# Value products of a group in two places of TensorE's step instead of three

## What was changed

The tuple gets another order; nothing else differs. The products with the first block of keys (`av0`) move from behind tiles 0 and 1 of the second scores to behind tiles 2 and 3 and the first scores `B0`, directly ahead of `av1`.

```diff
-STEP = ("B1", "p0", "av0", "p2", "B0", "av1", "p4", "max", "A1", "turn", "C", "p6", "project", "unit",
+STEP = ("B1", "p0", "p2", "B0", "av0", "av1", "p4", "max", "A1", "turn", "C", "p6", "project", "unit",
         "av3", "av2", "p8", "A0")
```

## The program it belongs to

```python
def reference(x, W_qkv, W_out, W_r, W_k, W_v, mu_r, mu_k):
    q, k, v = split(einsum('bti,oi->bto', x, W_qkv))      # 16 heads of 8
    q, k = rope(q), rope(k)
    scores = einsum('bhqd,bhkd->bhqk', q, k) / sqrt(8)
    attn = softmax(where(causal, scores, -inf))           # over keys
    o = einsum('bhqk,bhkd->bhqd', attn, v)
    x = layernorm(x + einsum('bti,oi->bto', o, W_out))
    x_prev = concatenate([zeros, x[:, :-1]], axis=1)
    xr, xk = mu_r * x + (1 - mu_r) * x_prev, mu_k * x + (1 - mu_k) * x_prev
    y = sigmoid(xr @ W_r.T) * (square(relu(xk @ W_k.T)) @ W_v.T)
    return layernorm(x + y)
```

## The kernel as it stood

| | |
|---|---|
| median of 3 runs | 404.25 us |
| profiled execution, its time / its span | 402.81 us / 401.1 us |
| busy: PE, DVE, ACT, POOL | 338.3 (84%), 309.4 (77%), 235.1 (59%), 164.5 (41%) us |
| second scores, PE, x512 | 86.5 us, mean 371 ns |
| value products, PE, x1024 | 88.6 us, mean 441 ns |
| exponentials, ACT, x320 | 173.4 us, mean 596 ns |

### Profiler output for the unedited kernel

How to read it: one execution, slowest core, us unless ns; L and a number is a source line. 1 busy time by engine, 2 the same in 40 slices (tenths; PEclk the granted TensorE clock), 3 DMA queues, 4 the chain that set the end, 5 groups by cost and what they waited for, 6 DMA issues and landing times.

```text
span 401.1 us, 8996 instructions
## 1 busy us (share of the span) xinstructions
PE 338.3 (84%) x3184; PEld 194.2 (48%) x3184; DVE 309.4 (77%) x486; ACT 235.1 (59%) x432; POOL 164.5 (41%) x284
## 2 busy tenths in 40 slices
PE   5569958399999999999999999999999996567810
PEld 2325534155555555655555555655654443345610
DVE  2728869378888888898888898898988534689974
ACT  2303330067777677777777767677767773666633
POOL 9515540033443343344334443443344331276734
PEclk9959985589999999999999999999999997699965
DMA  5788967422232233223222232233222000000007
GB/s 146 194 302 288 321 170 229 145 56 58 70 79 70 58 84 79 56 61 85 71 61 63 72 87 58 55 83 82 58 56 56 4 2 2 1 0 0 2 0 210
DMA packets 22666, 35.83 MB, mean 89 GB/s; under 512 B 5216, under 2 KB 11104, under 8 KB 22624
## 3 DMA queue, kind: packets, MB, share of 16 engines
q1 hardware_dynamic: 22624, 35.28, 31.2%
HBM read 22.15 MB, written 12.58 MB: 87 GB/s over the span
## 4 chain that ended last, share of the span: by engine, by line
PE 69%; DVE 8%; issue 6%; SPq 5%; DMA 5%; ACT 4%; DVEq 1%; POOL 0%; ACTq 0%; POOLq 0%
PE ps_av L421 20%; PE single L383 15%; PE pair L344 12%; PE pair L330 7%; PE pair L293 4%; DMA xt<-in_x_t 3%; PE single L445 2%; SPq L233 2%; PE single L430 2%; SPq L234 2%; PE single L372 2%; PE single L437 1%; DMA k_rows<-split 1%; DVE x L733 1%; PE single L489 1%
## 5 line engine op out<-in xcount | busy, mean ns | idle before, releaser
L546 ACT ACTIVATE probs<-single 128x512 f32<-128x512 f32 x320 | 173.4, 596 | 82.4 <-PE single L383 80.7
L649 DVE TENSOR_REDUCE nmax<-pair 128x8 f32<-128x1024 f32 (+2 forms) x160 | 190.6, 1221 | 35.8 <-PE pair L330 35.1
L886 POOL TENSOR_SCALAR_AFFINE_SELECT probs<-probs 128x512 f32<-128x512 f32 x128 | 79.7, 635 | 155.7 <-ACT probs L546 155.5
L383 PE MATMUL single<-qa,ka 64*128 64x384 f32 (+3 forms) x512 | 86.5, 371 | 7.8 <-DMA qa<-nmax_t 5.9
L421 PE MATMUL ps_av<-probs,vs 128*32 128x512 f32 (+3 forms) x1024 | 88.6, 441 | 0.1
L344 PE MATMUL pair<-ka,qa 62*128 62x512 f32 (+3 forms) x512 | 75.4, 360 | 7.1 <-DMA qa<-q_rows 4.9
L383 PEld LDWEIGHTS single<-qa,ka 64*128 64x128 f32 x512 | 47.3, 187 | 69.0 <-ACT probs L546 54.9
L330 PE MATMUL pair<-future,halves 64*128 64x256 bf16 (+1 forms) x640 | 60.4, 265 | 0.0
L344 PEld LDWEIGHTS pair<-ka,qa 62*128 62x128 f32 x512 | 46.5, 197 | 17.6 <-issue 9.5
L293 PE MATMUL pair<-xt,wqk_t 128*128 128x512 f32 x64 | 34.6, 692 | 12.5 <-DMA xt<-in_x_t 12.5
L856 POOL TENSOR_TENSOR rot<-rot_a,rot_b 128x512 f32<-128x512 f32 x16 | 22.7, 1419 | 23.6 <-DVE rot_b L641 19.3
(11 more groups left out here) (73 smaller groups left out, 304.8 us busy)
## 6 DMA issues: line engine op xcount, KB each, us to landing
ka<-k_rows SPq DMA_DIRECT2D x128, 64.0 KB, 2.6
qa<-q_rows SPq DMA_DIRECT2D x128, 64.0 KB, 2.7
q_rows<-split SPq DMA_DIRECT2D x8, 512.0 KB, 3.4
k_rows<-split SPq DMA_DIRECT2D x8, 512.0 KB, 3.1
xt<-in_x_t SPq DMA_DIRECT2D x8, 256.0 KB, 3.8
k_rows<-split SPq DMA_DIRECT2D x8, 256.0 KB, 3.8
out<-z_all SPq DMA_DIRECT2D x4, 512.0 KB, 4.4
qa<-nmax_t SPq DMA_DIRECT2D x64, 8.0 KB
```

What stands on the lines that cost most here:

```text
L383: return pe.matmul(bank_of("p2", n, t)[:, at:at + T - 128 * j], ka[rows, cc, tok + 128 * j:tok + 128 * j + 128], qa[rows, cc, tok + 128 * ...
L546: act.activation(probs[:, n % 2, t, :], bank_of("p2", n, t)[:, :], ACT.Exp, scale=SCALE).then_inc(S["exp_done"], 1)
L649: return dve.tensor_reduce(dst, src, AX.X, ALU.max, negate=True)
L886: pool.affine_select(out=view, in_=view, compare_op=ALU.is_ge, fill=0.0, base=0, pattern=[[0, view.shape[1]], [1, 128]], channel_multiplie ...
```

## Expected

TensorE was taken to bound the attention steps. Per step, 0.88 us of av0's columns less B0's 0.4 us earlier start gave about +0.45 us; over 31 steps +14 us on 404.25 made 418 us, range 411 to 423.

## Measured

Slower: a run takes 4.4% more time than it did.

The kernel takes 422.29 us, the median of 4 runs (419.62 to 423.09), against 403.78 us of the kernel before, measured beside it: a ratio of 1.0443, with a 95% interval of 1.0388 to 1.0499. The predicted time was 418 us with a range of 411 to 423. The change costs 18.5 us.

The account below looks back on a forecast made before the run.

Parts of the forecast that it names:

- TensorE bounds the steps and ScalarE has slack: Attention steps: TensorE is busy in nine tenths or more of nearly every slice, ScalarE idles 48.3 of 200 us.
- Three banks in rotation make tile 3 wait for the exponential of tile 0: Second scores: tile 3 takes tile 0's bank, and without av0 between, TensorE stands still for about 0.7 us.
- Nothing gives the stall back: Rest of the step: av0's masks are long done and later tiles keep their distances, so +0.45 us a step stays.
- The size of the stall: Each step: B0 starts 0.4 us sooner, but av0 behind it adds 0.88 us of columns; net about +0.45 us.
- The 0.05 us allowed from the end of the exponential to tile 3: Before tile 3: exponential 0 ends about 205.85, and tile 3 could start not before 205.9.
- the run of four exponentials: ScalarE, tiles 8, 9, 0, 1: begins at 204.15, lasts 2.27 us, so exponential 0 ends about 205.85.
- its 0.25 us: From tile 3 to B0: tile 3 not before 205.9, B0 near 206.15 instead of 206.56.
- Tile 2 was to start 0.34 us behind tile 0: Second scores without av0 between: tile 2 could start at 204.77 + 0.34 = 205.11, ahead of tile 3's wait.
- the case without a stall: Other side: exponential 0 early enough or stall absorbed, leaving 31 times 0.23 us saved, about 397 us; faster 0.06.
- One visit less to the value products: av0 joined to av1: saves leaving (some 0.12 us) and entering (0.11), about 0.23 us of TensorE's work a step.

## Review

### Why the prediction was right in direction and range, and short in size

The main cause of the loss: behind the change the products with the first block of keys (`av0`) no longer stand between tiles 0 and 1 of the second scores (`p0`) and tiles 2 and 3 (`p2`), and there TensorE, full before, now waits for PSUM banks that other engines still read. In the step followed in the rows the time from tile 0 to tile 4, the first of `p4`, grew from 3.13 to 3.75 us, 0.62 us; the mean of fourteen steps is 0.60 us, and 31 times that is 18.6 us against 18.5 us measured (422.29 against 403.78 us). With the results behind three reads left out (the exponentials of tiles 0 and 9 and the row maxima of the first scores A0) the changed order fell to 401.48 us while the old order, with the same left out, stayed at 404.94 us. The waits are thus the loss, and without them the change is a gain. The profiled executions lie 20.3 us apart; about 3.2 us of that go with a clock granted later in the first two steps (0.50 from 85 to 90 us, 1.00 before), which the prediction did not have and which the runs do not tie to the order. The measured time lies 0.7 us inside the upper end of the range.

Point by point:

- TensorE bounds the steps and ScalarE has slack. Right: with one exponential in ten left out the old order took 403.85 us against 403.58 us, and with two exponentials and one of VectorE's five maxima left out it was no faster either (404.94 against 404.14 us).
- Three banks in rotation make tile 3 wait for the exponential of tile 0. Right, and the largest wait: with that exponential alone left out the changed order took 408.63 us. In the trace of the changed kernel that exponential ends at 217.71 us and tile 3 starts at 217.76.
- Nothing gives the stall back. Right: the rest of the step, from tile 4 to the next tile 0, kept its length, 4.29 us before and 4.30 after.
- The size of the stall. The prediction put it at +0.45 us a step and 14 us; it was +0.62 us in the step shown and 18.5 us. Two terms were too small. Tile 3 was to start 1.13 us behind tile 0 (205.9 - 204.77) and started 1.21 us behind. The 0.05 us allowed from the end of the exponential to tile 3 was right. The end itself was put too early: the prediction took the run of four exponentials as evenly spaced and let that of tile 0 end at 205.85, 1.08 us behind its tile. In that same run it starts only at 205.33, behind a pause of 0.1 us in which ScalarE waits for tile 0, and ends at 205.93, 1.16 us behind its tile, as it does after the change (217.71 - 216.55). And the first scores B0, which stand between tile 3 and the value products, were to follow 0.25 us behind tile 3 and end 0.56 us later, 0.81 us up to the value products. It was 0.90 us, just as before the change. The prediction gives no working for its 0.25 us. If it counted tile 2, let in earlier, as work already done, that idea failed: with tiles 2 and 3 held until both could start, the same stretch was 0.90 us again. That kernel took 425.10 us against 422.29 us; the trace shows only a wait ahead of tile 3 that is 0.10 us longer, and the intervals overlap.
- Tile 2 was to start 0.34 us behind tile 0, with tile 3 as the only one that waits. This step missed, without harm to the sum: tile 2 started 0.53 us behind, held by the exponential of tile 9, and B0 would have waited for VectorE's maxima of the first scores A0, whose banks it takes, had tile 3 not been later still. Both came to light once the longest wait was gone: 408.63 us, still 5 us above the kernel before, and 401.48 us when they were gone too. The 397 us that the prediction named for the case without a stall were not reached.
- One visit less to the value products saves some TensorE time, forecast as 0.23 us a step. Right in kind; of the size, 0.14 us is shown: the two blocks joined take 220.30 - 218.66 = 1.64 us where they took 1.00 + 0.78 = 1.78 us apart. The other 0.09 us, for entering the block once less, vanished into the waits, and the runs don't isolate it. So in this step the 0.62 us are 0.76 us more from tile 0 to the value products (2.11 us, against 0.45 + 0.90 before), less 0.14 us. With the three results left out in both orders the two places won (404.94 - 401.48) / 31 = 0.11 us a step, or 0.09 us against the untouched kernel measured beside them (404.14 us), which may be less than the visit is worth, since a wait for tile 0's own matmul had to stay in that kernel.

The Trainium skill, on its page TensorEngine Tiling (Array Packing), section Key Properties, says that a change of tiling mode drains TensorE. The scores here use 64 rows of the array and the value products 32 columns, and the 0.14 us that the trace shows for the joined blocks agrees with it; the draining itself is not seen in a row.

That the block of value products was merely too long is refuted. With av0 and av1 just as joined, but directly behind tiles 0 and 1, the kernel took 409.76 us. There the block covers the exponential of tile 0, and what is left is a smaller wait of the same kind, tile 5 for the bank of tile 2.

### What to carry to other kernels

When an engine shows no idle time, ask of each item in its order not only what it costs but what wait it covers: follow each rotating buffer from its writer through its reader to the next writer, and compare that time with the work between. Here an item of 1.00 us stood between two uses of a bank, and the second can start no sooner than 1.21 us behind the first. Moved away, it saved 0.14 us at the block that it joined and made the stretch ahead of that block 0.76 us longer. Price the second and third wait behind the longest one too, since they set what is left when the first is mended: here 5 us. And when an item of another engine waits for the one you are timing, look at it by itself: a run of instructions printed as one can hide a short pause.

### What the runs showed of the hardware

- Two halves of the array's rows work side by side, but here a lone half gave no head start: tile 2 started 0.68 us ahead of tile 3 (217.08 and 217.76), and yet from tile 3 to the value products it took 0.90 us, the same as when both tiles started at once. B0's first matmul started with tile 3 at 217.76, behind which it stands in TensorE's order, so the half that was ahead stayed idle until tile 3 started, and the other half set the end.
- A stall can be nearly invisible in TensorE's own busy time. Over 200 to 300 us, TensorE is called busy for 97.54 of 100 us after, with steps 0.6 us longer; the matmuls' brackets hold 0.18 us in the step shown, those of the weight loads 0.30 and 0.50 us. A weight load's idle time alone proves nothing either, since before the change tile 2's stood at 0.84 us while av0 kept the array at work; the sure reading is the distance from start to start.
- Exponentials of 0.59 to 0.60 us start 0.49 us apart when their input is ready (205.33 and 205.82, 217.11 and 217.60), so they overlap by 0.1 us. The one that has to wait for its tile starts 0.69 us behind the one ahead (204.64 and 205.33), and the timeline prints all of them as one run, without a mark.
- Tile 3 follows the end of the exponential that frees its bank by 0.05 us after the change (217.71 and 217.76), and by 0.15 us with tiles 2 and 3 held back until both could start (209.41 and 209.56). Where the 0.10 us come from is open.
